# Quantisation work cut into pieces between the maxima, and value matmuls moved behind the scores in the steps after an eviction

**Trace summary.** The page is one execution under the profiler, slowest core; times in us unless marked ns, Lnnn a source line. Parts: engine busy times, 40 slices in busy tenths (PEclk is TensorE's granted clock), DMA queues, the critical chain, the costliest instruction groups (busy, mean ns, idle before and its releaser), DMA issues.

```text
span 885.6 us, 19717 instructions
## 1 busy us (share of the span) xinstructions
PE 768.9 (87%) x6813; PEld 258.1 (29%) x6813; DVE 753.5 (85%) x869; ACT 645.1 (73%) x1246; POOL 176.6 (20%) x226
## 2 busy tenths in 40 slices
PE   2678768899987998889897989898989898999997
PEld 1345421223222222222222323232322232323243
DVE  7898979899997898879897998899879988999752
ACT  2565520698977897879796878788878877898963
POOL 5100023104220412032202320142005100510100
PEclk9699975799999999989998989999989989999998
DMA  5244422002112011110202020202020202020261
GB/s 140 69 130 170 147 91 38 3 16 51 45 22 48 21 35 33 32 36 16 52 16 52 16 52 14 52 18 52 15 52 17 51 15 53 16 52 17 68 176 48
DMA packets 53076, 45.37 MB, mean 51 GB/s; under 512 B 19920, under 2 KB 41824, under 8 KB 52960
## 3 DMA queue, kind: packets, MB, share of 16 engines
q1 hardware_dynamic: 52960, 43.84, 19.4%
HBM read 20.20 MB, written 23.58 MB: 49 GB/s over the span
## 4 chain that ended last, share of the span: by engine, by line
PE 45%; DVE 42%; issue 6%; ACT 5%; DMA 1%; SPq 0%; ACTq 0%; POOL 0%; POOLq 0%
DVE mx L647 30%; PE obank L998 17%; PE mxbank L936 15%; PE bank L983 4%; PE bank L965 3%; ACT probs L821 2%; ACT o_e L839 2%; PE mxbank L911 2%; PE mxbank L913 1%; DVE amax_h L210 1%; DVE late L578 1%; PE mxbank L1026 1%; PE bank L980 1%; DMA x_all<-in_x 1%; DVE late L226 1%
## 5 line engine op out<-in xcount | busy, mean ns | idle before, releaser
L647 DVE TENSOR_REDUCE mx<-mxbank 128x1 f32<-128x1024 f32 x512 | 591.7, 1214 | 76.9 <-PE mxbank L936 76.6
L821 ACT ACTIVATE probs<-bank 128x512 f32<-128x512 f32 x1024 | 548.2, 596 | 132.3 <-PE bank L965 114.8
L936 PE MATMUL mxbank<-kst,qst 48*128 48x512 bf16 x1024 | 328.8, 404 | 58.8 <-DVE mx L647 33.7
L998 PE MATMUL obank<-probs,v_g 128*32 128x256 f32 x4096 | 337.9, 403 | 12.8 <-ACT o_e L839 12.6
L965 PE MATMUL bank<-qst,kst 51*128 51x512 bf16 x1024 | 321.6, 394 | 0.0
L998 PEld LDWEIGHTS obank<-probs,v_g 128*32 128x32 f32 x4096 | 82.0, 109 | 224.5 <-issue 131.9
L936 PEld LDWEIGHTS mxbank<-kst,qst 48*128 48x128 bf16 x1024 | 61.3, 95 | 276.0 <-DVE mx L647 183.2
L965 PEld LDWEIGHTS bank<-qst,kst 51*128 51x128 bf16 x1024 | 67.2, 94 | 13.8 <-ACT probs L821 11.3
L448 POOL TENSOR_TENSOR mrow<-mxT,zero 128x32 bf16<-128x32 f32 x32 | 11.9, 372 | 275.5 <-DVE mxT L655 275.5
L440 POOL COPY v_g<-v_all 128x288 f32<-128x288 f32 x16 | 7.6, 472 | 247.7 <-PE obank L998 161.3
L983 PE MATMUL bank<-wdT,wguT 128*128 128x128 f32 (+1 forms) x192 | 34.0, 320 | 0.0
(11 more groups left out here) (99 smaller groups left out, 451.2 us busy)
## 6 DMA issues: line engine op xcount, KB each, us to landing
stacks_dram<-qk_p SPq DMA_DIRECT2D x96, 128.0 KB
o_dram<-o_e SPq DMA_DIRECT2D x30, 256.0 KB, 2.1
qst<-stacks_dram SPq DMA_DIRECT2D x32, 192.0 KB, 3.7
kst<-stacks_dram SPq DMA_DIRECT2D x32, 192.0 KB, 4.5
x_all<-in_x SPq DMA_DIRECT2D x4, 512.0 KB, 5.9
out_y<-h_all SPq DMA_DIRECT2D x8, 256.0 KB, 2.4
rowmax_dram<-mrow SPq DMA_DIRECT2D x96, 8.0 KB
late<-o_dram SPq DMA_DIRECT2D x3, 512.0 KB, 5.3
```

The source lines that it names most:

```text
L647: nc.vector.tensor_reduce(mx[:, half, col:col + 1], mxbank[n % 2][:, :], AX_X, ALU.max).then_inc(max_read, 1)
L821: nc.scalar.activation(probs[:, slot(G, s), ORDER[j], :], bank[e % 3][:, :], ACT.Exp, scale=SCALE).then_inc(probs_ready, 1)
L936: m = nc.tensor.matmul(mxbank[n % 2][:, s * 512:(s + 1) * 512], qst[64 * p:64 * p + KROWS, par, half, i, t * P:(t + 1) * P], kst[64 * p:64 ...
L998: m = nc.tensor.matmul(obank[32 * k:32 * k + 32, cols], v_g[:, par, st, k, :], probs[:, slot(G, s), k, cols], start=(st == 0 and part == 0 ...
```

**Starting point.**

| what | value |
|---|---|
| time, median of three | 887.78 us |
| profiled execution | 887.41 us, span 885.6 us |
| busy: PE, DVE, ACT, POOL | 768.9, 753.5, 645.1, 176.6 us |
| chain that ended last | PE 45%, DVE 42%, issue 6%, ACT 5% |
| VectorE maxima, L647, 512 of them | 591.7 us, mean 1214 ns |
| two job steps that nothing holds up, on TensorE (from the transposes at 535.09 to 540.86 us) | 5.77 us |
| granted TensorE clock, 523 to 536 us | 0.74 |

**Task.**

```python
# x: (4, 1024, 128) f32; 16 heads of size 8
def attn(x):
    qkv = (x @ W_qkv.T + b_qkv).reshape(B, T, H, 3 * hs)
    q, k, v = qkv[..., :hs], qkv[..., hs:2 * hs], qkv[..., 2 * hs:]
    p = softmax(einsum('bthd,bshd->bhts', q, k) / sqrt(hs))
    return einsum('bhts,bshd->bthd', p, v).reshape(B, T, C) @ W_out.T + b_out
def fp4_quant_dequant(x):            # blocks of 16 along the last dimension
    scale = maximum(max(abs(xb)) / 6, 1e-12)
    return nearest_of_fp4_grid(xb / scale) * scale
def ffn(x):                          # fp4_linear quantises both operands
    h = silu(fp4_linear(x, w_gate)) * fp4_linear(x, w_up)      # 352 wide
    return fp4_linear(h, w_down)
xn = layernorm(x)
out = x + attn(xn) + ffn(xn)
```

**Modification.** VectorE's scales and offsets are cut into four pieces each, one between the two maxima tiles of each of the steps 4 to 7. GpSimd's `restore_h` moves behind the next row maxima. The scales of chunk 0 move ahead of the last gates of the first stage. The first score tiles wait less at the start, and ScalarE waits for the biases later. In steps 1 and 9 both halves of the value matmuls stand behind both maxima tiles and all four scores.

```diff
-WSTEPS, XSTEPS, HSTEPS = 4, 9, 4
+WSTEPS, XSTEPS, HSTEPS = 4, 9, 7
@@ GpSimd
                 add_ffn(G)
+                if not last:
+                    max_parts(G + 1, 0)
                 if G % 2 == 1 and not last:
                     restore_h(G // 2 + 1)
-                if not last:
-                    max_parts(G + 1, 0)
+            scale_h(0)
             pool.wait_ge(vg_zero, 1)
             pool.wait_ge(v_ready, CHUNKS * CT)
             group_values(0, 0)
-            scale_h(0)
@@ VectorE
+            def amax_part(c, n):
+                wait(dve, hq_ready, c)
+                src = h_all[:, c * 2 * HALF + n * HALF:c * 2 * HALF + (n + 1) * HALF]
+                nc.vector.tensor_reduce(amax_h[:, 0, n * (HB // 2):(n + 1) * (HB // 2)], blocks(src), AX_X, ALU.max,
+                                        apply_absolute_value=True).then_inc(quant_step, 1)
+            def scale_and_inverse(c):
+                am, sc, r0 = (amax_h[:, i, :] for i in range(3))
+                dve.wait_ge(quant_step, h_steps(c) + 2)
+                nc.vector.tensor_scalar(sc, am, 1.0 / 6.0, 1e-12, ALU.mult, ALU.max).then_inc(quant_step, 1)
+                dve.wait_ge(quant_step, h_steps(c) + 3)
+                nc.vector.reciprocal(r0, sc).then_inc(quant_step, 1)
+            def shrink_inverse(c): ...
+            def binades_part(c, n): ...
+            def offset_part(c, n): ...
+            def rounding_share(G, i):
+                c = G // 2 + 1
+                if G % 2 == 0:
+                    if i < 2:
+                        amax_part(c, i)
+                    elif i == 2:
+                        scale_and_inverse(c)
+                    else:
+                        shrink_inverse(c)
+                elif i < 2:
+                    binades_part(c, i)
+                else:
+                    offset_part(c, i - 2)
@@ first stage, last chunk
+                if c == CHUNKS - 1:
+                    for i in range(4):
+                        rounding_share(-2, i)
@@ group on VectorE
-                    if G % 2 == 0 and G < GROUPS - 2:
-                        scales_h(G // 2 + 1)
-                    if G % 2 == 1:
-                        offset_h(G // 2 + 1)
-                    maxima(G + 1, 0, 0, 16)
+                    for i in range(4):
+                        maxima(G + 1, 0, 2 * i, 2 * i + 1)
+                        if G < GROUPS - 2:
+                            rounding_share(G, i)
+                        maxima(G + 1, 0, 2 * i + 1, 2 * i + 2)
+                    maxima(G + 1, 0, 8, 16)
@@ before group 0
-            scales_h(0)
             maxima(0, 0, 0, 4)
-            offset_h(0)
+            for i in range(4):
+                rounding_share(-1, i)
             maxima(0, 0, 4, 16)
@@ ScalarE, first stage
-            act.wait_ge(b_in, 64)
             normalised(0)
             xn_turned(0)
+            act.wait_ge(b_in, 64)
             first_parts(0)
@@ group on TensorE
-                        if s > 0:
+                        if s % BT == 1:
+                            for piece in range(2 * part):
+                                weigh(G, par, s - 1, piece)
+                        elif s > 0:
                             weigh(G, par, s - 1, part)
@@ TensorE before group 0
-            pe.wait_ge(gated, CHUNKS * CT)
-            pe.wait_ge(ones_in, 64)
             pe.wait_ge(stacks_in, 16 * STACK_DMAS)
             for k in range(LEAD):
-                row_scores(0, 0, k // BT, k % BT)
+                for part in range(4):
+                    if k == 0 and part % 2 == 0:
+                        pe.wait_ge(gated, CHUNKS * CT - 1 + part // 2)
+                    row_scores(0, 0, k // BT, k % BT, (part,))
+            pe.wait_ge(ones_in, 64)
```

**Effect.** Run time went down by 4.3%.

The changed kernel took 850.09 us (median of four runs, 847.59 to 851.44) against 888.09 us; the ratio is 0.9568, with a 95% interval of 0.9539 to 0.9596. The forecast was 848 us, within 838 to 862. The profiled execution took 850.0 us, with a span of 848.2 us against 885.6.

A forecast was written before the change was run, and what follows sets the result against it. TensorE and VectorE were taken to pace each other through the two maxima buffers. Savings of 30 (even groups), 8 (odd), 3 (value matmuls) and 2 us (first stage) sum to 43; less a little, 848 us, range 838 to 862.

The forecast's parts named there:

- a part of the price is the clock: Even groups: TensorE stands still for 2.56 us, then its matmuls take 0.60 us instead of about 0.39 at the lower clock.
- The slower outcome: Pieces still lower the clock and doubled value matmuls delay the next tile 0.64 us at 30 evictions: 907 us; slower, chance 0.03.
- The even groups: First two job steps save 4.8 us, the next two give back some 0.5; net 4.3 in each of seven groups, 30 us.
- The odd groups: Two steps from the first job to the third come down from 7.18 to about 6.0 us; 8 us for seven groups.
- The value matmuls behind the scores: Value matmuls lose a 12.6 us wait in 28 places; only 3 us credited, as the fourth score still needs a bank.
- The first stage: Scales of chunk 0, moved into idle time of the first stage, give 2 us.
- pieces that would fall badly: A little taken off the 43 us sum, for cut pieces of VectorE's work that land badly, before saying 848 us.

**Why the prediction was right, and where its terms were off.**

**The main cause.** The gain comes from VectorE's quantisation work being cut into pieces that stand in the steps where TensorE has a down-projection job anyway. With the pieces cut and the value matmuls left in their old places (the small edits of the first stage and of GpSimd stayed) the kernel took 856.63 us against 888.38 us; with the value matmuls moved and nothing cut, 891.62. In the traces of before and after, the stretches from the first job to the next eviction, 14 groups, account for 34.1 of the 37.4 us of span (24.9 in even, 9.2 in odd groups). With the scales of the even groups alone put back into one row the time was 883.7 us.

**Why the same work costs less.** The prediction said that the row of scales stops TensorE through the two maxima buffers, and that a part of the price is the clock. Both are shown. In the kernel before, one even group kept the full clock, and its stretch from the first job to the eviction took 13.97 us; the other six took 15.40 to 16.71, and the granted clock between their first two jobs was 0.60 to 0.80 in each of the six. Cut, the stretch is 12.04 us at full clock. Taken over seven groups, (13.97 - 12.04) x 7 = 13.5 us are the stop itself, and the remaining 11.4 of the 24.9 came with the lower clock. This division rests on the one group that kept its clock; with the value matmuls moved and nothing cut, two of the seven kept it, and took 13.97 and 13.95. The slower outcome that the forecast allowed for, each piece still stopping TensorE long enough to lower the clock, did not occur: the longest of these waits is 0.3 us, and the granted clock is 1.00 over the first two job steps of all seven even groups. The Trainium skill, "TensorE: Matmul & The Clock Gate", Part 1, says that the clock follows how busy the array has been of late; the trace agrees, as the clock fell behind six of the seven stops of 2.5 us: at once in two groups (matmuls of 0.60 instead of 0.39 us), and in four only after the first tile or two, which still took 0.39.

**That the place counts, not the cutting alone.** With the same four pieces in steps 8 to 11, which have no job, the kernel took 871.34 us, 21 us more than with them in steps 4 to 7. VectorE has next to no idle time to give there (in the changed kernel 0.36 of the 18.79 us between the two evictions of an odd group), so that stretch grew from 18.79 to 20.07 us while the job stretch gained 0.09.

**The even groups: 30 us forecast, 24.9 measured.** The forecast took the saving of two job steps and multiplied it by seven. The term that was too large is its starting point: two steps at 11.23 us, read in one group, which is the longest of the seven. The seven pairs of steps average 10.11 us (8.49 to 11.23), because the clock does not fall alike in each. The other numbers held: 6.2 us for two steps after the change (6.4 forecast), and 0.35 us given back in the next two steps (0.5 forecast).

**The odd groups: 8 us forecast, 9.2 measured.** Two steps went from 7.18 to 5.86 us; the forecast was 6.0. VectorE's offsets there fit almost wholly beside the jobs: the four job steps take 11.34 us to the eviction, against 11.25 in group 14, which has no such work.

**The value matmuls behind the scores: 3 us forecast, and no single figure measured.** The forecast credited little for the wait for the eviction, since other things would take its place. That wait, 12.6 us, did go, and at full clock its going was worth next to nothing: the weight loads of the scores wait for exponentials instead (23.2 us against 6.0), the move in step 9 costs 0.04 us between two undisturbed evictions (18.79 against 18.75), and the move in step 1 gains 0.10 from the eviction after step 0 to the first job of an undisturbed group (9.69 against 9.79).

Yet undoing the move in the changed kernel cost 6.5 us, while the move alone gained nothing in the kernel with whole rows (ratio 1.0031, 1.0001 to 1.0061), and from the kernel before to the changed one all that lies outside the job stretches and the first stage fell by only 1.8 us. What the forecast left out is step 1: with the move in step 1 alone the kernel took 848.83 us, in step 9 alone 856.18, not at all 856.63, so step 1 is what pays. The traces point to the six groups at the start of the loop, where TensorE comes back from a stop, mostly at the lower clock, but no run isolates them: these six steps take 16.6 us with the move and 19.5 without, 2.8 us of the 6.5; with the move in step 1 alone they take 16.4, in step 9 alone 17.7. Where the rest of the 6.5 us comes from is open. The stop where the loop begins again also differed between runs (20.8 to 25.7 us in sum over six), and no run shows that the order of the value matmuls causes that. Open too is why the move gains nothing while the quantisation work stands in whole rows.

**The first stage: 2 us forecast, 1.4 measured.** The first job copy comes at 165.84 us instead of 167.28. The edits of the first stage weren't tested by themselves; in the six traces that have them the copy comes at 164.76 to 166.44 us, in the two that don't at 167.28 and 167.96.

**The sum: 848 us forecast, 850.09 measured.** That it came so near is in part luck. The terms add up to 43 us, of which the even groups were 5 too large, and about 3 had been taken off for pieces that would fall badly, which none of the traces shows; the two nearly cancel.

**What to carry to other kernels.**

Work of the pacing engine that feeds a later stage is best cut and set into steps where the other engine has extra work: the same pieces four steps later cost 21 us more. A stop of TensorE like the one of 2.5 us here should be priced with the lower clock that can follow it, and from all its instances, since here the same stop cost 1.9 us in one group and up to 4.7 in another. A wait that disappears from the list is no gain until the next thing that its engine needs is seen to be ready.

**What the runs showed of the hardware that was not expected.**

In the row of scales of the kernel before, a VectorE operation on 128x88 elements took 0.52 us, while GpSimd added two tiles:

```profile
524.28 0.52 DVE L212 TENSOR_SCALAR amax_h<-amax_h 128x88 f32<-128x88 f32 x1
```

```profile
524.01 0.72 POOL L426 TENSOR_TENSOR x_all<-x_all,bout_b 128x256 f32<-128x256 f32 x1
```

It ended at 524.80, just behind GpSimd's 524.73. In the changed kernel, where GpSimd is idle at that point, the same operation took 0.19 us: 0.33 us less in each even group. The Trainium skill, "SBUF — State Buffer", "Who interferes with whom", says that certain VectorE operations and GpSimd lock a shared port pair against each other for a whole instruction; the trace agrees with that, but no run tested it by itself. With the even scales back in one row, and GpSimd again at its addition, the operation took 0.45 to 0.47 us in all seven groups.

Within one kernel the time went with the mean granted clock of the run: with the value matmuls moved and nothing cut, nine runs went from 884.61 and 884.75 us at 0.932 and 0.935 to 893.79 us at 0.922.
